# First chunks of x alone, then the weights in rows of 4 KB, in an adaLN + retention kernel

**Trace summary.** The page is one execution under the profiler, slowest core; times in us unless marked ns, Lnnn a source line. Parts: engine busy times, 40 slices in busy tenths (PEclk is TensorE's granted clock), DMA queues, the critical chain, the costliest instruction groups (busy, mean ns, idle before and its releaser), DMA issues.

```text
span 403.9 us, 7676 instructions; the slowest of 8 cores (399.7 to 403.9 us)
## 1 busy us (share of the span) xinstructions
PE 330.5 (82%) x2762; PEld 170.3 (42%) x2762; DVE 243.4 (60%) x520; ACT 166.7 (41%) x257; POOL 26.4 (7%) x52
## 2 busy tenths in 40 slices
PE   0041864999999999999989999999398779999654
PEld 0031332345555545555435555445243335444322
DVE  0170474457567587454784443997678867888534
ACT  1178037007643117644002343244203376666692
POOL 4026000000000000000020000010200000010000
PEclk9999999799999999999999999999779979999875
DMA  7999999999947580067029600060512222988435
GB/s 162 213 178 171 240 212 194 206 195 171 239 67 118 92 148 11 2 97 115 0 50 161 209 2 2 2 210 2 160 49 53 52 54 42 205 259 212 170 156 208
DMA packets 28084, 51.38 MB, mean 127 GB/s; under 512 B 18255, under 2 KB 18511, under 8 KB 25872
## 3 DMA queue, kind: packets, MB, share of 16 engines
q0 software_dynamic: 8656, 31.86, 42.0%
q1 hardware_dynamic: 18816, 17.59, 14.9%
q10 hardware_dynamic: 576, 1.45, 1.5%
HBM read 60.20 MB, written 8.39 MB: 170 GB/s over the span
## 4 chain that ended last, share of the span: by engine, by line
PE 57%; DVE 17%; DMA 9%; ACT 7%; issue 7%; DVEq 1%; POOL 0%; ACTq 0%; POOLq 0%
PE ps_a L802 25%; PE ps_a L793 12%; DMA ybf<-wm 9%; ACT qf L583 4%; DVE lst L254 2%; PE ps_b L821 2%; DVE lst L255 2%; PE psY L869 2%; PE psY L860 2%; DVE xa L473 2%; PE psM L743 2%; PE ps_b L928 2%; PE psM L770 2%; PE ps_a L928 1%; DVE ybf L460 1%
## 5 line engine op out<-in xcount | busy, mean ns | idle before, releaser
L793 PE MATMUL ps_a<-hT,wq_sb 128*128 128x512 bf16 x256 | 63.0, 404 | 4.1 <-DVE hT L279 2.8
L802 PE MATMUL ps_a<-wv_sb,hT 128*128 128x512 bf16 x256 | 60.8, 380 | 0.0
L373 DVE TENSOR_TENSOR st<-ps_b,kb_sb 128x512 bf16<-128x512 f32 x64 | 41.2, 685 | 30.5 <-PE ps_b L821 30.4
L802 PE MATMUL ps_a<-wk_sb,hT 128*128 128x512 bf16 x256 | 58.4, 379 | 1.1 <-DVE kt L362 0.9
L495 ACT ACTIVATE sd<-mv,epst 128x1 f32<-128x1 f32 x32 | 9.6, 300 | 81.6 <-DVE mv L257 70.3
L793 PEld LDWEIGHTS ps_a<-hT,wq_sb 128*128 128x128 bf16 x256 | 25.4, 102 | 37.1 <-issue 12.5
L353 DVE SCALAR_TENSOR_TENSOR qf<-ps_a,kf_sb,tabq 128x512 bf16<-128x512 f32 x32 | 23.9, 748 | 27.6 <-PE ps_a L793 27.6
L928 PE MATMUL ps_a<-wq_sb,ybf 128*128 128x512 bf16 x128 | 32.8, 415 | 6.6 <-DVE ybf L460 3.0
L542 ACT CAST vt<-ps_a 128x512 bf16<-128x512 f32 x32 | 18.7, 585 | 46.5 <-PE ps_a L802 46.5
L802 PEld LDWEIGHTS ps_a<-wk_sb,hT 128*128 128x128 bf16 x256 | 24.2, 98 | 28.9 <-issue 2.4
L362 DVE TENSOR_TENSOR kt<-ps_a,kf_sb 128x512 bf16<-128x512 f32 x32 | 22.0, 686 | 19.6 <-PE ps_a L802 19.5
(11 more groups left out here) (131 smaller groups left out, 410.0 us busy)
## 6 DMA issues: line engine op xcount, KB each, us to landing
ybf<-wm POOLq DMA_DIRECT2D x12, 1024.0 KB, 14.4
xa<-x POOLq DMA_DIRECT2D x12, 512.0 KB, 19.9
xa<-x SPq DMA_DIRECT2D x10, 512.0 KB, 15.8
out<-xa SPq DMA_DIRECT2D x8, 512.0 KB, 2.9
wq_sb<-wq POOLq DMA_DIRECT2D x8, 256.0 KB, 32.6
wk_sb<-wk POOLq DMA_DIRECT2D x2, 1024.0 KB, 36.6
wv_sb<-wv POOLq DMA_DIRECT2D x2, 1024.0 KB, 51.3
wq_sb<-wo POOLq DMA_DIRECT2D x1, 2048.0 KB, 17.0
```

The lines of the kernel that those rows point to most:

```text
L373: done(v.tensor_mul(st[c % 2][:, 1024 * gg + 512 * rnd:1024 * gg + 512 * (rnd + 1)], ps_b[:, 512 * gg:512 * (gg + 1)], mask), ("S", c, rnd))
L793: mm = t.matmul(ps, wq[:, 1024 * h + 128 * dc:1024 * h + 128 * (dc + 1)], hT[c % 3][:, 512 * dc:512 * (dc + 1)], start=(dc == 0), stop=(dc ...
L802: mm = t.matmul(ps, hT[c // 4 % 3][:, 512 * dc + 128 * i:512 * dc + 128 * (i + 1)], w[:, 4096 * h + 512 * dc:4096 * h + 512 * (dc + 1)], s ...
```

**Starting point.**

| | before |
|---|---|
| median of 3 runs | 406.13 us (405.94 to 406.6) |
| profiled execution, its own time | 405.44 us |
| its span, slowest core | 403.9 us (cores: 399.7 to 403.9) |
| TensorE busy | 330.5 us, 82% |
| VectorE busy | 243.4 us, 60% |
| ScalarE busy | 166.7 us, 41% |
| GpSimd busy | 26.4 us, 7% |
| mean granted clock of TensorE, slowest core | 0.949 |
| DMA over the span | 51.38 MB, mean 127 GB/s |

**Reference program.**

```python
mod = (silu(c) @ wmod).reshape(8, 6, 1, 1024)      # c: 8x1024, wmod: 1024x6144
sa, ca, ga, sb, cb, gb = mod[:, 0], ..., mod[:, 5]
ga = sign(ga) * max(|ga|, 0.25); gb = sign(gb) * max(|gb|, 0.25)
h = layernorm(x) * (1 + ca) + sa                    # x: 8x2048x1024, f32
q, k, v = h @ W_q.T, h @ W_k.T, h @ W_v.T           # 16 heads of 64
attn = (q k^T) * gamma_h ** (t - s) [t >= s] / 8
y = groupnorm(attn @ v)                             # per head, over time and channels
x = x + ga * (y @ W_o.T)
h = layernorm(x) * (1 + cb) + sb
s = h @ Win + bin; g = sum(relu(s * W1 + b1) * W2) + b2
x = x + gb * (g @ Wout + bout)
```

**Modification.** GpSimd's queue now waits for the first chunk of x. It then issues every weight in transfers whose rows are 1024 f32 values (4 KB in DRAM): each wm in four, wk and wv in eight each, wq as before. The semaphores count 64 in place of 16. x 4 to 7 leave that queue; SyncE's queue issues them once wm 2 is in (and their buffer is free), and x 8 and later once the second half of wk is in. TensorE does the matmuls of wm 0 after the four transposes in place of ahead of them.

```diff
--- before.py
+++ after.py
@@ -641,22 +641,21 @@
         @blk.gpsimd
         def _(g):
             def wm_load(k):
-                g.dma_start(stage(k), wm_d[k, :, :]).then_inc(S[f"s_wm{k}"], 16)
-
+                for h in range(4):
+                    g.dma_start(stage(k)[:, 1024 * h:1024 * (h + 1)],
+                                wm_d[k, :, 1024 * h:1024 * (h + 1)]).then_inc(S[f"s_wm{k}"], 16)
+
+            g.wait_ge(S["s_x0"], 16)
             for k in range(4):
                 wm_load(k)
             for j in range(8):
                 g.dma_start(wq[:, 1024 * j:1024 * (j + 1)], wq_d[j, :, :]).then_inc(S[f"s_wq{j}"], 16)
-                for c in {3: (4, 5), 4: (6,), 5: (7,)}.get(j, ()):
-                    g.wait_ge(S["a_hn"], c - 3)
-                    g.dma_start(xa[c - 4][:], x_d[128 * c:128 * (c + 1), :]).then_inc(
-                        S[f"s_xq{c - 4}"], 16)
-            for h in range(2):
-                o = 4096 * h
-                g.dma_start(wk[:, o:o + 4096], wk_d[:, o:o + 4096]).then_inc(S[f"s_wk{h}"], 16)
-            for h in range(2):
-                o = 4096 * h
-                g.dma_start(wv[:, o:o + 4096], wv_d[:, o:o + 4096]).then_inc(S[f"s_wv{h}"], 16)
+            for i in range(8):
+                o = 1024 * i
+                g.dma_start(wk[:, o:o + 1024], wk_d[:, o:o + 1024]).then_inc(S[f"s_wk{i // 4}"], 16)
+            for i in range(8):
+                o = 1024 * i
+                g.dma_start(wv[:, o:o + 1024], wv_d[:, o:o + 1024]).then_inc(S[f"s_wv{i // 4}"], 16)
             for half in range(2):
                 g.dma_start(windup[:].rearrange("p (c m) -> p c m", c=8)[:, :, 64 * half:64 * half + 64],
                             win_d[:, :].rearrange("p (c m) -> p c m", c=8)).then_inc(S["s_win"], 16)
@@ -697,11 +696,15 @@
                 if c >= 4:
                     s.wait_ge(S["a_hn"], c - 3)
                 s.dma_start(xa[c % 4][:], x_d[128 * c:128 * (c + 1), :]).then_inc(
-                    S[f"s_x{c % 4}"], 16)
+                    S[f"s_xq{c % 4}" if 4 <= c < 8 else f"s_x{c % 4}"], 16)
 
             x_load(0)
             x_load(1)
             s.dma_start(iota_sb, io_d[:, :]).then_inc(S["s_io"], 16)
+            s.wait_ge(S["s_wm2"], 64)
+            for c in range(4, 8):
+                x_load(c)
+            s.wait_ge(S["s_wk1"], 64)
             for c in range(8, NCH):
                 x_load(c)
             for t in range(NCH + 7):
@@ -729,7 +732,7 @@
         def _(t):
             def mod(k):
 
-                t.wait_ge(S[f"s_wm{k}"], 16)
+                t.wait_ge(S[f"s_wm{k}"], 64)
                 sl, h = SLICES[k // 2], k % 2
                 if sl in (0, 1, 3, 4):
                     ps = psKV if k < 2 else psM
@@ -796,7 +799,7 @@
                 else:
                     w, sem = (wk, "k") if kind == "k" else (wv, "v")
                     if c == 0:
-                        t.wait_ge(S[f"s_w{sem}{h}"], 16)
+                        t.wait_ge(S[f"s_w{sem}{h}"], 64)
                     i = c % 4
                     for dc in range(8):
                         mm = t.matmul(ps, hT[c // 4 % 3][:, 512 * dc + 128 * i:512 * dc + 128 * (i + 1)],
@@ -876,12 +879,12 @@
 
             t.wait_ge(S["d_seq"], vm["silb"])
             t.wait_ge(S["s_kb"], 16)
-            mod(0)
             turn(0)
             turn(1)
-            mod(1)
             turn(2)
             turn(3)
+            mod(0)
+            mod(1)
             mod(2)
             mod(3)
             ks, mods = 0, 4
```

**After the run.** The edit cost 2.2% of the run time.

The changed kernel took 415.18 us (414.69 to 415.76, median of 4 runs) against 406.06 us before: ratio 1.0223, 95% interval 1.0204 to 1.0242, so 9.1 us slower. The profiled execution took 415.36 us, its slowest core 413.8 us.

What follows compares the result with a forecast made beforehand. Bound by arrival of modulation weights: 2.5 us start, 8.3 for x 0 to 3, 23.2 for four weights, 34 us; sharing with x 4 to 7 puts the fourth at 39.8, not 40.6. 0.8 to 1.2 less: 405.1 us (401.5 to 409.0).

Steps and rivals of the forecast that it cites:

- What bounds the kernel: Before the first q block: the arrival of modulation weights limits, one DMA wait from 3.28 to 40.64 us.
- x 0 to 3 alone first, at about no cost: Opening: x 0 to 3 and constants, 2.67 MB at 3.1 us per MB, take 8.3 us ahead of the weights.
- 1 MB of weights costs 5.8 us, whatever its rows: First four modulation weights: 1.0 us of TensorE work plus 4.8 waited between the last two, so four cost 23.2 us.
- x 4 to 7 take half of the engines: Beside the fourth weight: its 5.8 us become 11.6, landing at 39.8; first q weight 1.4 us behind x, just in time.
- The chain behind the fourth q block only shifts: Second group of q: limited by VectorE's and ScalarE's order, not by a transfer, so it shifts with the first group.
- The way to the other side: Weights in four times the rows cost a tenth more; fourth weight near 42.5, q weights late, 409 us; slower 0.28.

**Why the prediction was wrong.**

It forecast 405.1 us, somewhat faster; the kernel took 415.18 us against 406.06. Two parts of the change cost the time. The weights' rows of 4 KB, read out of longer rows in DRAM, cost 5.2 us: with them put back to 16 KB the changed kernel took 409.66 us, and alone in the old kernel they made 411.19 us (ratio 1.0128). x 4 to 7 in front of the q weights cost 3.9 us: with them put back the changed kernel took 411.78 us. The wait for x 0 with the moved matmuls cost at most 0.4% (407.88 us when done alone, interval of the ratio 0.9994 to 1.0038). These are differences of ratios to the kernel before, each taken beside its own runs of it; each ratio has an interval of 0.2 to 0.4% to either side, so that the two make up the measured 9.1 us is no closer than 1 or 2 us.

**What bounds the kernel: right.** The arrival of the modulation weights sets the start of the q blocks (the third then waited for its own weight, see below), and what is lost there is kept to the end. The q blocks of the second group started at 80.05 us in place of 70.43, and the span grew by 9.9 us.

**x 0 to 3 alone first, at about no cost: right within the 0.4%.** These chunks have to come anyway, and the engines are busy with them. The first weight's packets ran from 12.6 us on, where the sum had 10.8. The chunks' early arrival was worth nothing either: VectorE's wait for x fell from 13.5 to 4.6 us without a gain.

**1 MB of weights costs 5.8 us, whatever its rows: wrong, and the larger step.** That price was read from transfers with rows of 16 KB and carried over to four transfers that each read 4 KB out of every 16. In the changed kernel the matmuls of the last three of the four weights stood 9.1 and 9.8 us apart (29.68, 38.75, 48.50 us). A stretch with nothing but these weights shows the same without the x loads: from 24 to 38 us the engines were full (104.8%) and wrote 1.73 MB, where rows of 16 KB gave 2.25 MB in the same order (over all cores 1.73 to 1.95 against 2.17 to 2.35). By these figures a weight costs about 8.5 us in the new rows and 6.5 in the old, an estimate; so 5.8 us, the shortest distance between two weights in the kernel before, was low for the old rows too.

Most of that comes from where the rows lie and not from their length. With the weights packed in DRAM, so that the same 4 KB rows follow one another, the same stretch gave 2.36 MB (2.27 to 2.40 over all cores) and the kernel took 411.86 us in place of 415.18; that step of 3.0 us is good to 2.3 us, and what is left of the 5.2 was not taken apart. The slow pieces, 2.6 to 4.2 us for 256 KB, went to 1.5 to 1.8 (2.7 for the first). Row length by itself is smaller: the packets' median was 173 ns for 4 KB read and 625 ns for 16 KB, a tenth more per byte, and in what the full engines wrote in those 14 us even that does not show. That GpSimd writes many more transfers while these weights move is not the reason: with all that follows them issued only after the third weight, the kernel took 416.09 us and the slow pieces stayed. The Trainium skill, page "DMA: Bandwidth & Descriptors", section "Latency and other measured facts", reports lower rates when rows lie at large power-of-two distances in HBM, 512 KB and up, with channel aliasing as its unproved reading, and advises contiguous tiles or a padded pitch. Here the pitch was 16 KB, and the packed layout helped as that advice says; which memory channels were hit no run here shows. Why only some pieces were slow, and why wk and wv, with a pitch of 32 KB, kept to 1.4 to 2.1 us apiece until x 8 ran beside them, stays open.

**x 4 to 7 take half of the engines: right; what they displace: wrong.** The prediction let them share with the fourth weight only, lengthening it from 5.8 to 11.6 us, and had the q weights follow undisturbed at 1.4 us each, the first just in time. The share was as said. From 48 to 51 us in the changed kernel, q0 with the q weights and q1 with x (packets, MB, share of 16 engines):

```profile
q0 software_dynamic: 159, 0.28, 55.0%
q1 hardware_dynamic: 160, 0.57, 53.9%
```

But x was issued at 38.74 us, when the third weight was known to be in, and its packets ran from 42.6 us on, when all but the last quarter of the fourth was through. So they met mostly the q weights: 256 KB of those took 2.7, 2.7, 3.3 and 2.2 us, where they took 1.3 to 1.5 with x 4 to 7 put back. The first q block started 2.6 us behind the start of the fourth weight's matmuls in place of 2.0, and the third waited for its weight until 57.26 us. With x 4 to 7 put back, the fourth weight's matmuls started 1.1 us earlier, the fourth q block was done 2.0 us earlier (58.97 us against 60.98) and the second group's blocks started 3.2 us earlier. The Trainium skill, page "DMA: Bandwidth & Descriptors", section "Queues, rings and completion order", says that each DMA engine takes turns between its queues by packets. The counts of 159 and 160 agree. So shorter rows also give away the share of their queue. In the kernel before, from 66 to 84 us, q0 carried rows of 16 KB and q1 the 4 KB rows of x, again packet for packet but at four times the share:

```profile
q0 software_dynamic: 321, 2.37, 82.3%
q1 hardware_dynamic: 317, 1.17, 19.9%
```

**The chain behind the fourth q block only shifts: nearly.** It lost 1.3 us more. The eight matmuls of the seventh q block, from 68.26 us on, took 3.06 us in place of 1.74 before: there TensorE was granted the lower of its two levels, 1.2 GHz (granted clock 0.50 from 68.5 to 71.9 us, against 1.00 through this block before), after a wait of 3.3 us for a chunk's norm that had been 2.6. Such a slow block went with x's new place: in the timelines of the six cores of each run that have all these matmuls, it took 2.8 to 3.6 us on 20 of 24 cores in the four kernels with x 4 to 7 in front, and 1.89 us on 22 of 24 in the four with x behind. It makes up 1.2 of the 3.2 us; that the gaps between the first q blocks bring the lower clock on was not tried.

**The way to the other side was named and too small.** It was that four times as many rows cost the engines a tenth more, 409 us. The tenth is what the single packets show; the place of the reads, worth some 3 us, and x's turns beside the first q weights were missing.

**What to carry to other kernels.**

A price per MB read from one transfer holds for its row length and for its place in DRAM; before a transfer is cut in columns, ask whether the pieces are still contiguous, and if smaller pieces are wanted, pack them in DRAM. Even so the packed kernel stayed slower than the one before (411.86 us, ratio 1.0150). Queues share an engine packet by packet, so shorter rows on one queue give bandwidth to the others: a load that is moved ahead on its own queue has to be charged to whatever moves at the time its packets run, some microseconds after its issue, not to what moves when it is issued. Holding bulk loads back while smaller, earlier needed ones fill the engines costs little, here 0.4% at most.

**What was not expected of the hardware.**

Eight cores reading 4 KB out of every 16 had slow stretches, some of them at the same pieces (3.1 to 4.2 us at the start of wm 0 on seven of eight, 2.8 to 3.2 at the start of wm 2 on all), others not (1.4 to 3.0 at the start of wm 3), with the engines shown as busy. In such a piece a part of the packets is slow: on core 0 the mean of a packet was 433 ns in the first of wm 0 and 400 in the first of wm 2 (medians 372 and 291), where most pieces had 172 to 218. Packed, the first piece of wm 2 took 1.3 to 1.8 us on all eight.

The first packets of x 4 to 7 ran 3.5 to 4.3 us after SyncE's issue on the eight cores of the changed kernel, but 1.0 to 2.5 us after it in the kernel in which GpSimd had issued nothing behind the first four weights by then. Why, no run here shows.
